# A routed-expert stage whose two norms take their roots on another engine, one slot earlier, and one empty tile fewer

## What was changed

One tile is left out of every loop: `WORK` = 71, and `tiles_of(q)` is 3 for the last quad, in the loads, the matmuls, the norms and the scatters. For all quads the reciprocal root is now taken on ACT as exp(-0.5 ln(var + eps)): two activations on 128x4, the second waiting for the first. POOL keeps only the scatters. On DVE, L2153 and L2154 (before) are gone, and one instruction `less_mean` makes minus mean times root. Slots: roots a on ACT at 4q+7 and `less_mean` at 4q+8; `norm_a` 4q+8 and 4q+9; `affine` 4q+10; `stats_b` 4q+11; roots b on ACT at 4q+12, `less_mean` 4q+13; `norm_b` 4q+14 and 4q+15; `add_x1` and `scatter` 4q+16.

```diff
-    BY_POWER = QUADS - 3
-    ROOT_STEPS = 6
+    ROOT_STEPS = 3
+    WORK = TILES - 1
...
+    def tiles_of(q):
+        return min(4, WORK - 4 * q)
...
     def tile(s, slot):
-        return [s - slot] if 0 <= s - slot < TILES else []
+        return [s - slot] if 0 <= s - slot < WORK else []
...
-            for i in range(4):
+            for i in range(tiles_of(q)):
                 sp.dma_start(rows[:, q % RINGS, i, :], routed[bass.ds(first[i], P), :])\
...
-        def root(n, s_var, s_out, q):
-            act.wait_ge(s_var, q + 1)
-            act.activation(spread[n][:, :], vare[n][:, :], ACT.Sqrt).then_inc(s_out, 1)
+        def root(n, s_stats, s_out, s_used, q):
+            act.wait_ge(s_stats, 2 * q + 2)
+            if q >= 1:
+                act.wait_ge(s_used, q)
...
+            act.activation(rstd[n][:, :], (mv_a, mv_b)[n][:, :, 1], ACT.Ln, bias=eps[:, 0:1]).then_inc(s_out, 1)
+            act.wait_ge(s_out, ROOT_STEPS * q + 1)
+            act.activation(rstd[n][:, :], rstd[n][:, :], ACT.Exp, scale=-0.5).then_inc(s_out, 1)
...
             for half in range(2):
-                for q in due(s, 9 + half):
...
-                for q in due(s, 15 + half):
+                for q in due(s, 14 + half):
                     norm_b(q, half)
-            for q in by_newton(due(s, 7)):
-                root(0, S["variance_a"], S["roots_a"], q)
-            for q in by_newton(due(s, 13)):
-                root(1, S["variance_b"], S["roots_b"], q)
+                for q in due(s, 8 + half):
+                    norm_a(q, half)
+            for q in due(s, 7):
+                root(0, S["stats_a"], S["roots_a"], S["zn_ready"], q)
+            for q in due(s, 12):
+                root(1, S["stats_b"], S["roots_b"], S["z_out_ready"], q)
...
+        def less_mean(n, s_out, s_used, q):
+            dve.wait_ge(s_out, ROOT_STEPS * q + 2)
             if q >= 1:
...
+                dve.wait_ge(s_used, q)
+            dve.scalar_tensor_tensor(out=shift[n][:, :], in0=(mv_a, mv_b)[n][:, :, 0], scalar=-1.0, in1=rstd[n][:, :],
+                                     op0=ALU.mult, op1=ALU.mult).then_inc(s_out, 1)
...
+            for q in due(s, 13):
+                less_mean(1, S["roots_b"], S["z_out_ready"], q)
+            for q in due(s, 8):
+                less_mean(0, S["roots_a"], S["zn_ready"], q)
             for q in due(s, 6):
                 stats_a(q)
-            for q in due(s, 17):
+            for q in due(s, 16):
                 add_x1(q)
-            for q in by_newton(due(s, 8)):
-                invert(0, S["roots_a"], S["zn_ready"], q)
+            for q in due(s, 10):
+                affine(q)
             for q in due(s, 11):
-                affine(q)
-            for q in due(s, 12):
                 stats_b(q)
...
-            for q in by_power(due(s, 8)):
-                root(0, S["variance_a"], S["roots_a"], S["zn_ready"], q)
-            for q in by_power(due(s, 13)):
-                root(1, S["variance_b"], S["roots_b"], S["z_out_ready"], q)
-            for q in due(s, 17):
+            for q in due(s, 16):
                 scatter(q)
```

More of the change, by code:

```diff
@@ L2009, in slot @@
                 for i in range(2):
-                    sp.wait_ge(S[f"out_scattered{i}"], 32 * QUADS)
+                    sp.wait_ge(S[f"out_scattered{i}"], 16 * sum(tiles_of(q) for q in range(i, QUADS, 2)))
         return slot
@@ L2021, in turn_y @@
             elif i == 0:
-                pe.wait_ge(s_rows[q % 4], 64 * (q // 4 + (q % 4 > 0)))
+                pe.wait_ge(s_rows[q % 4], 16 * sum(tiles_of(r) for r in range(q % 4 or 4, q + 1, 4)))
             if t == 0:
@@ L2109, in norm_b @@
             if half == 0:
-                act.wait_ge(S["roots_b"], root_steps(q + 1))
+                act.wait_ge(S["roots_b"], ROOT_STEPS * (q + 1))
                 if q >= 2:
                     act.wait_ge(S["res_ready"], 2 * (q - 1))
-            for i in (2 * half, 2 * half + 1):
+            for i in range(2 * half, min(2 * half + 2, tiles_of(q))):
                 a = act.activation(z_out[:, q % 2, i, :], z[:, q % 2, i, :], ACT.Identity,
@@ L2124, in slot, with stats @@
             for half in range(2):
-                for q in due(s, 9 + half):
[L2126 to L2130, removed]
-                for q in due(s, 15 + half):
-                    norm_b(q, half)
-            for q in by_newton(due(s, 7)):
-                root(0, S["variance_a"], S["roots_a"], q)
-            for q in by_newton(due(s, 13)):
-                root(1, S["variance_b"], S["roots_b"], q)
+                for q in due(s, 14 + half):
+                    norm_b(q, half)
+                for q in due(s, 8 + half):
[4 more added lines that the diff above has]
+                root(1, S["stats_b"], S["roots_b"], S["z_out_ready"], q)
         return slot
     def vector(dve):
-        def stats(src, stat, mv, var_eps, less_mean, s_bn, s_var, s_root, q):
-            for i in range(4):
+        def stats(src, stat, mv, s_bn, s_used, q):
+            for i in range(tiles_of(q)):
                 b = dve.bn_stats(stat[:, i, :], src(i))
@@ L2146, in stats, with row @@
             dve.sem_inc(carrier, 1)
-            for i in range(4):
+            if q >= 1:
+                dve.wait_ge(s_used, ROOT_STEPS * q)
+            for i in range(tiles_of(q)):
                 b = dve.bn_aggr(mv[:, i, :], stat[:, i, :])
             b.then_inc(s_bn, 1)
+        def less_mean(n, s_out, s_used, q):
+            dve.wait_ge(s_out, ROOT_STEPS * q + 2)
             if q >= 1:
[L2151 to L2154, removed]
+                dve.wait_ge(s_used, q)
+            dve.scalar_tensor_tensor(out=shift[n][:, :], in0=(mv_a, mv_b)[n][:, :, 0], scalar=-1.0, in1=rstd[n][:, :],
+                                     op0=ALU.mult, op1=ALU.mult).then_inc(s_out, 1)
         def stats_a(q):
[L2157 to L2162, removed]
+            dve.wait_ge(S["expert_summed"], 4 * q + tiles_of(q))
+            stats(lambda i: ps_f[q % 3][:, i * D:(i + 1) * D], stat_a, mv_a, S["stats_a"], S["roots_a"], q)
+        def row(i, n):
+            return w["rows"][:, i, :].unsqueeze(1).broadcast_to([P, n, D])
         def affine(q):
+            n = tiles_of(q)
             dve.wait_ge(S["zn_ready"], q + 1)
@@ L2171, in affine @@
                 dve.wait_ge(S["z_out_ready"], q - 1)
-            dve.tensor_tensor(z[:, q % 2, :, :], zg[:, :, :], row(5), ALU.add).then_inc(S["z_ready"], 1)
+            dve.tensor_tensor(z[:, q % 2, 0:n, :], zg[:, 0:n, :], row(5, n), ALU.add).then_inc(S["z_ready"], 1)
         def stats_b(q):
             dve.wait_ge(S["z_ready"], q + 1)
[L2176 to L2193, removed]
+            stats(lambda i: z[:, q % 2, i, :], stat_b, mv_b, S["stats_b"], S["roots_b"], q)
         def add_x1(q):
+            n = tiles_of(q)
             dve.wait_ge(S["z_out_ready"], q + 1)
```

37 lines of the change are left out of this document (11 added, 26 removed).

## The program it belongs to

```python
idx = jnp.argmax(y @ Wg.T, axis=-1)                 # y: 8192 rows of 128, each goes to one expert
for e in range(8):
    h = jax.nn.relu(y @ W1[e] + b1[e])              # 128 -> 512
    moe = moe + (idx == e) * (h @ W2[e] + b2[e])    # 512 -> 128
z = layer_norm(y + moe) * g2 + be2                  # norm a, then scale and shift
x = x1 + (z - mean(z)) / sqrt(var(z) + 1e-5)        # norm b, then the residual
```

## The kernel as it stood

| | |
|---|---|
| three runs, median (lowest to highest) | 1257.35 us (1256.58 to 1257.95) |
| the profiled execution: span | 1257.2 us (no other time is given for it) |
| busy share of the span | PE 89%, DVE 83%, ACT 82%, POOL 80% |
| a stretch of pure expert work, 1180 to 1200 us | PE 99%, POOL 80%, ACT 67%, DVE 60%, clock 1.00 |
| from the last matmul to the end | about 1226 to 1257 us |

### Profiler output for the unedited kernel

One profiled execution on the slowest core, in us unless ns is written; L12 is line 12 of the kernel. 1 busy time (PEld: TensorE's weight loads), 2 busy tenths in 40 slices (PEclk: granted clock), 3 DMA queues, 4 the chain that ended last, 5 costly groups with the idle time before them and its releaser, 6 DMA issues. The chain is left out here.

```text
span 1257.2 us, 29298 instructions
## 1 busy us (share of the span) xinstructions
PE 1122.1 (89%) x8868; PEld 939.1 (75%) x8868; DVE 1044.1 (83%) x2086; ACT 1025.8 (82%) x2140; POOL 1007.9 (80%) x825
## 2 busy tenths in 40 slices
PE   6799999999999999999999999877799997999990
PEld 2487877877878778787787877877466667989990
DVE  5599999999999999999999999996678887555564
ACT  4899899998998989989899899984479985556672
POOL 6498998989989889898898998986436776678875
PEclk9899999999999999999999999998799999999995
DMA  2223333333333232333333233341465556876640
GB/s 76 85 85 102 101 89 100 99 98 105 88 100 99 96 100 86 113 88 98 103 86 111 79 100 92 101 143 59 126 161 137 159 149 186 258 242 211 204 153 28
DMA packets 149637, 147.65 MB, mean 117 GB/s; under 512 B 46768, under 2 KB 99698, under 8 KB 149518
## 3 DMA queue, kind: packets, MB, share of 16 engines
q1 hardware_dynamic: 144142, 133.64, 36.5%
q0 software_dynamic: 5376, 12.63, 2.9%
HBM read 103.57 MB, written 23.24 MB: 101 GB/s over the span
## 5 line engine op out<-in xcount | busy, mean ns | idle before, releaser
L999 POOL TENSOR_TENSOR cm<-rows_or_blocks 128x1024 f32<-128x1024 f32 x256 | 618.1, 2423 | 81.4 <-DVE rows_or_blocks L834 76.2
L834 DVE TENSOR_TENSOR_SCAN rows_or_blocks<-abuf,hstate,bank 128x512 f32<-128x512 f32 x512 | 613.0, 1259 | 20.8 <-ACT abuf L668 7.4
L462 PE MATMUL bank<-ident,cm 128*128 128x128 f32 x2048 | 256.0, 273 | 2.8 <-POOL cm L999 2.7
L462 PEld LDWEIGHTS bank<-ident,cm 128*128 128x128 f32 x2048 | 230.3, 142 | 3.5 <-POOL cm L999 3.5
L668 ACT ACTIVATE abuf<-delta,aneg 128x512 f32<-128x512 f32 x256 | 166.8, 714 | 2.1 <-DVE rows_or_blocks L834 2.0
L668 ACT ACTIVATE abuf<-xg_or_delta,aneg 128x512 f32<-128x512 f32 x256 | 166.7, 714 | 0.0
L442 PE MATMUL bank<-ident,ub 128*128 128x128 f32 x1024 | 140.6, 279 | 27.1 <-ACT ub L679 16.7
L442 PEld LDWEIGHTS bank<-ident,ub 128*128 128x128 f32 x1024 | 115.7, 142 | 55.4 <-issue 25.7
L359 PE MATMUL bank<-xnT,rows_or_blocks 128*128 128x512 f32 x256 | 125.5, 607 | 1.0 <-ACT halo L596 1.0
L679 ACT ACTIVATE ub<-vs_or_uT,bT 128x256 f32<-128x256 f32 x256 | 108.7, 499 | 0.2
L679 ACT ACTIVATE ub<-uT,bT 128x256 f32<-128x256 f32 x256 | 108.6, 499 | 0.1
(11 more groups left out here) (298 smaller groups left out, 2114.6 us busy)
## 6 DMA issues: line engine op xcount, KB each, us to landing
rows_or_blocks<-c_rows SPq DMA_DIRECT2D x256, 256.0 KB, 3.2
w_of_tile<-w SPq DMA_DIRECT2D x72, 256.0 KB
rows_or_blocks<-routed SPq DMA_DIRECT2D x72, 128.5 KB
xin<-in_x SPq DMA_DIRECT2D x16, 256.0 KB, 3.6
xres<-in_x SPq DMA_DIRECT2D x16, 256.0 KB, 3.8
x_rows<-x1t SPq DMA_DIRECT2D x16, 256.0 KB, 3.5
xg_or_delta<-x_rows SPq DMA_DIRECT2D x16, 256.0 KB, 3.7
v_rows<-vs_or_uT SPq DMA_DIRECT2D x16, 256.0 KB, 3.4
```

The costliest lines, as they stand in the source:

```text
L462: mm = pe.matmul(ps_y[j // 2][:, (j % 2 * CH + c) * P:(j % 2 * CH + c + 1) * P], cm[:, n % CM_RING, c, j * P:(j + 1) * P], ident[:, :], is ...
L834: dve.tensor_tensor_scan(hbuf[:, n % RING, c, :], abuf[:, n % RING, c, :], ps_bx[n % 2 * CH + c][:, :], hstate[:, bass.ds(g * (NST * CH) + ...
L999: pool.tensor_tensor(cm[:, n % CM_RING, :, :], hbuf[:, n % RING, :, :], c, ALU.mult).then_inc(s_cm, 1)
```

## On the chip

The kernel now needs 0.55% less time.

The changed kernel takes 1250.06 us (median of 4 runs, 1249.54 to 1251.24), the kernel before 1257.61 (4 runs): ratio 0.9945, 95% interval 0.9933 to 0.9957. The profiled execution took 1249.54 us, with a span of 1247.7.

What follows compares the result with a forecast made beforehand. POOL's chain of roots and scatters (8.80 us a quad against PE's 8.48) was taken to bound the experts, then the closing scatters. 2.12 + 1.28 + 2.57 + 3.66 + 1.83 - 0.4 = 11.06 gave 1246.3 us, range 1243.8 to 1250.0.

Steps and rivals of the forecast that it cites:

- The step that failed: Before tile 23: with roots off POOL, ACT no longer waits for POOL's root, so PE's gap of 2.57 us goes.
- the pace stays: Experts: something else, late weights or ACT's copies, holds PE at 8.8 us a quad; 1250.0 us, chance 0.15.
- Its 64% for the DMA engines: Expert stretch: DMA engines 64% busy at 214 GB/s, cited in favour of late weights holding PE's pace.
- Pace: Tiles 23 to 71: POOL with only scatters no longer sets the pace, 2.12 us a tile, gaining 3.66.
- Roots on ACT: Experts: an Ln and Exp pair takes 0.45 us on ACT, without table load, hidden by 0.9 us of slack.
- The point of 1.8 a pair: ACT becoming the bound: at 1.8 us a pair the whole gain of 11.06 is used up; chance 0.04.
- the forecast's rule: Experts: if a pair holds ACT over 1.35 us, each root delays PE by the rest, 24 times.
- The tile left out and the end: Last tile: 2.12 us of PE's pace and a 1.28 scatter; end: first scatter 6.9 after the last matmul, before 8.73.
- shorter chains: After the last matmul: shorter chains on DVE and ACT bring quad 15's first scatter 1.83 us sooner.
- collision: End: scatters and two-input DVE instructions lock each other out; 0.4 us lost, bounds 0 and 2.0, by the skill's rule 3.5.
- The T + 3.35: End: DVE asks at T + 3.35, after ACT's halves and quad 15's norm_b have ended; T is the last matmul's end.
- The start of the sum: Whole run: the sum starts from the span of 1257.2 us, with 0.15 added at the end for the median.

Runs made afterwards that it cites:

- e1: Changed kernel with the second four pad DMAs two slots later (84 and 88 for 84 and 86): 1248.93 us, ratio 0.9938 to the kernel before.
- e2: Kernel before with only the second four pad DMAs moved two slots later: 1257.87 us, ratio 1.0009.
- e7: Changed kernel with both groups of pad DMAs later, at slots 88 and 89 for 84 and 86: 1251.66 us, ratio 0.9962.
- e13: Changed kernel with pads at 84 and 88, norm_b at 13 and 14, add_x1 in slot 15, scatters still in 16: 1248.09 us, ratio 0.9930.
- e14: Changed kernel with pads at 87 and 88, norm_b at 13 and 14, add_x1 in slot 15, scatters still in 16: 1248.69 us, ratio 0.9935.
- e5: Changed kernel with one more Ln and Exp behind each root, value unchanged: 1251.86 us, ratio 0.9969.
- e6: Changed kernel with each root made longer by three more Ln and Exp pairs: 1272.44 us, ratio 1.0133.
- e3: Changed kernel with the 72nd tile put back: 1253.28 us, ratio 0.9976.
- e9: Changed kernel with pads at 84 and 88, norm_b at 13 and 14, add_x1 and scatters in slot 15: 1249.70 us, ratio 0.9943.
- e10: Changed kernel with pads at 87 and 88, norm_b at 13 and 14, add_x1 and scatters in slot 15: 1252.04 us, ratio 0.9957.

## Afterwards

### Why the forecast was wrong

- **The step that failed:** "Nor does ACT wait for it before tile 23. That gives 2.57". ACT indeed waits no more, but PE does, for weights that SP issues behind the pads. I followed the copies and POOL to this place and not SP's queue, which is the next in line: 13.71 us from tile 20 to 25 became 13.97. That is 2.83 of the 3.13 that the experts' part fell short of (11.06 forecast, 7.93 measured). With SP's order as it was, the kernel before had only the 0.42 between landing and use to give at this place. The landings, e1, e2 and e7 show the cause, e13 and e14 that more than half of the term can be had.
- **The rival "the pace stays"** named the right resource, weights landing late, and the wrong place: it put the wait in every quad, and argued against it that 1117.60 to 1119.72 "ran at 2.12 with all loads going". Those tiles ran behind a stall that had given the weights time. Its 64% for the DMA engines was read at 1180 to 1200 us; where these weights travel, the trace of the kernel before has 99%:

```profile
1110.00:1115.00 5.00, 2.85 (x25) 2.45 (x23) 1.65 (x11) 0.61 (x2) 4.30 (x6) 1.00 0.99 297
```

- **Pace, right:** 3.63 for 3.66; POOL has time to spare.
- **Roots on ACT, right:** pair 0.43 (0.45 taken), slack 1.08 (0.9), and e5 shows that half a microsecond more costs the pace nothing. The Trainium skill ("ScalarE: Activation LUTs", Table sets) says that Ln and Exp share a set; the trace agrees, since no table load stands among the pairs of the 18 quads. The point of 1.8 a pair, from which the kernel would be slower, is too high: at 1.87 e6 is 17.0 us above the kernel before. Its 23 waits made the pace 17.28 longer, 0.75 for each where the forecast's rule gives 0.52 (1.87 less 1.35), and the end grows by 2.79 too.
- **The tile left out and the end, right in sum, in part by luck:** scatter, shorter chains and collision were 1.28 + 1.83 - 0.4 = 2.71 together, and 2.57 came; by e3 the scatter's part was 0.90. Quad 15's first scatter came at T + 6.95 (6.9 forecast; T is the end of the last matmul), but not for the forecast reason. DVE had the rows ready at T + 5.79, 0.26 sooner than reckoned, and by the 0.87 from there the scatter would have come at T + 6.66. POOL was busy with quad 14's scatters until T + 6.65, which I had not seen, and took 0.30 to the next: the two errors cancel. (The T + 3.35 at which DVE was to ask for quad 16 does not follow from its terms, which give T + 2.35; it came at T + 2.24, and the sum doesn't hang on it.)
- **A collision, right in kind and near in size:** of the eleven scatters two took 1.23 and 1.25 instead of 0.98, 0.52 in all; 0.4 was taken. Two of quad 14's took 0.47 longer together, and held quad 15's first back by 0.29. DVE's timeline has what runs beside the scatters at 1221.94, 1224.67, 1226.27 and 1232.95:

```profile
1221.56 0.66 DVE L2161 TENSOR_TENSOR zg<-zn,row_params 128x512 f32<-128x512 f32 x1
...
1224.42 0.69 DVE L2177 TENSOR_TENSOR res<-z_out,rows_or_blocks 128x512 f32<-128x512 f32 x1
...
1226.08 0.56 DVE L2161 TENSOR_TENSOR zg<-zn,row_params 128x384 f32<-128x384 f32 x1 [0.18 <-ACT zn L2096]
...
1228.38 0.69 DVE L2177 TENSOR_TENSOR res<-z_out,rows_or_blocks 128x512 f32<-128x512 f32 x1
...
1232.80 0.55 DVE L2177 TENSOR_TENSOR res<-z_out,rows_or_blocks 128x384 f32<-128x384 f32 x1
```

Each of these scatters starts inside a DVE instruction shown, when 0.28, 0.44, 0.37 and 0.40 us of it are left, and is 0.15, 0.32, 0.25 and 0.27 longer. The Trainium skill ("SBUF — State Buffer", Who interferes with whom) says that the later of the two is blocked until the other is done; the trace agrees within 0.13 us for these four. It does not agree where both start together: in the middle of the experts nine scatters begin within 0.01 us of the second half of `affine` (L2165), take their 0.98 all the same, and DVE's instruction takes 0.72 for 0.69. One of the nine, on POOL and on DVE:

```profile
1139.86 0.98 POOL L2203 DMA_INDIRECT out<-res,tokens  x1 [0.30 <-issue]
```

```profile
1139.86 0.72 DVE L2165 TENSOR_TENSOR z<-zg,row_params 128x512 f32<-128x512 f32 x1
```

So a whole 0.69 for each of five, as I reckoned by that page, did not come.
- **The start of the sum:** I added 0.15 to the span for the median, but an execution's own time is 1.84 above its span here. The execution of before that I had profiled started its experts 1.57 later than that of after, which nearly made up for it: 3.13 + 1.84 - 0.15 - 1.57 = 3.25, the distance from 1246.3 to the profiled 1249.54 but for rounding.

Open: the profiled experts' parts differ by 7.9 to 8.1 us, medians by 6.8 to 7.5, and single runs of the kernel before range from 1251.28 to 1259.60. What varies in the executions that were not profiled, beyond the experts' start and the first twenty tiles, no trace here shows.

### What to carry to other kernels

A stall that is taken away gives its time back only if everything else that the stalled engine needs next is early by that much: for the first instruction after the stall, list each thing that it waits for (here weights on SP's queue) and compare issue and use, with the stall taken out. A transfer that was in time behind a stall is no evidence that it will be in time without it. And where two programs share a queue, moving one's work a slot moves the other's too: e9 lost on POOL's queue more (1.71 behind tile 25) than it gained at the end (0.76).

### What the runs showed of the hardware

- The way of a weight load gets long when much is under way. The window of the changed kernel in which tile 23's weights travel (columns as in the earlier trace rows):

```profile
1110.00:1115.00 5.00, 3.87 (x33) 3.43 (x31) 3.19 (x18) 3.45 (x10) 3.54 (x4) 1.00 0.98 319
```

With the DMA engines 98% busy these 256 KB landed 5.1 us after their issue, and PE had waited for the last 2.33 of them. Tile 27's, as large and issued at 1117.78, landed in 2.35, with the engines half busy:

```profile
1117.80:1120.10 2.30, 2.30 (x23) 2.30 (x22) 0.16 (x1) 2.03 (x7) 1.94 (x2) 1.00 0.50 175
```

- Four DMAs in a row hold SP's queue for 1.9 to 2.4 us (L1244 and L1965 above), so a place in the list alone delays what stands behind by that much.
- A scatter that started inside a two-input instruction of DVE, with 0.28 to 0.44 us of it left, took longer by the rest less some 0.12 us; the nine that started together with one did not. DVE's own that started inside a scatter were not longer (0.69 at 1228.38, inside the scatter of 1227.80, as at 1233.42 in the earlier trace rows).
- PE's granted clock fell to its lower level for 3.4 us at waits of 3.00 (e5), of 0.71 and 1.94 one after the other (e7) and of 1.99 (e10), and stayed at 1.00 at the 2.33 of the changed kernel and the 2.57 of the kernel before. At the lower level eight matmuls took 1.92 us for 1.06.
